# Local feed-forward layers: reciprocal deviation as a power on GpSimd, gelu's table kept on ScalarE

**Profiler page.** The page is one execution under the profiler, slowest core; times in us unless marked ns, Lnnn a source line. Parts: engine busy times, 40 slices in busy tenths (PEclk is TensorE's granted clock), DMA queues, the critical chain, the costliest instruction groups (busy, mean ns, idle before and its releaser), DMA issues. The chain is left out here.

```text
span 6618.3 us, 178451 instructions
## 1 busy us (share of the span) xinstructions
PE 5572.6 (84%) x75307; PEld 3144.6 (48%) x75696; DVE 4524.2 (68%) x6166; ACT 3526.8 (53%) x6654; POOL 2587.9 (39%) x1798
## 2 busy tenths in 40 slices
PE   8758998759879898988888885889889888888898
PEld 6324444223326465555555552333455555555554
DVE  4337654367748585968686765765878787868696
ACT  1223555216656565656565651556566666656565
POOL 3010000010017474747474651000666565757474
PEclk9879999869999899999999996999899999999999
DMA  0011110020103222323222222110332222223232
GB/s 12 10 46 26 26 26 7 4 49 16 16 33 79 67 73 68 76 69 76 69 72 73 69 76 59 20 17 1 89 84 62 83 65 80 70 76 76 69 76 75
DMA packets 207872, 353.84 MB, mean 53 GB/s; under 512 B 46740, under 2 KB 90644, under 8 KB 202932
## 3 DMA queue, kind: packets, MB, share of 16 engines
q1 hardware_dynamic: 205984, 338.66, 20.1%
q10 hardware_dynamic: 1080, 3.54, 0.3%
HBM read 110.68 MB, written 10.56 MB: 18 GB/s over the span
## 5 line engine op out<-in xcount | busy, mean ns | idle before, releaser
L1455 POOL TENSOR_TENSOR la_tm<-la_raw,l_tables 128x512 f32<-128x512 f32 x768 | 1146.2, 1493 | 951.8 <-ACT la_raw L1243 886.0
L939 ACT ACTIVATE ca_p<-ca_s 128x512 f32<-128x512 f32 (+3 forms) x1920 | 912.0, 533 | 931.0 <-PE ca_s L843 606.3
L962 DVE TENSOR_REDUCE ca_mx<-ca_a 128x1 f32<-128x1024 f32 (+7 forms) x1152 | 1013.1, 909 | 491.0 <-PE ca_a L843 300.3
L1121 PE MATMUL la_proj<-l_qkv,la_xs 128*128 128x512 f32 x2304 | 1194.0, 618 | 151.7 <-DMA la_xs<-l_xa 90.0
L1443 POOL TENSOR_TENSOR la_rp<-la_rp,la_tm 128x512 f32<-128x512 f32 x720 | 1032.4, 1444 | 16.2 <-DVE la_rp L1360 16.2
L1360 DVE TENSOR_TENSOR la_rp<-la_raw,l_tables 128x512 f32<-128x512 f32 x768 | 805.5, 1049 | 157.8 <-ACT la_raw L1243 157.5
L1013 POOL TENSOR_TENSOR l_tables<-l_tables,l_qk_scale 128x1024 f32<-128x1024 f32 x56 | 139.3, 2518 | 1668.7 <-ACTq L59 1181.2
L867 PE MATMUL ca_a<-ca_k,ca_q 128*128 128x512 bf16 (+3 forms) x1835 | 555.9, 368 | 224.6 <-DMA ca_q<-c_zero 85.5
L899 PE MATMUL ca_s<-ca_q,ca_k 128*128 128x512 bf16 (+3 forms) x1808 | 547.0, 351 | 53.6 <-DMA ca_q<-ca_mt 33.9
L1243 ACT ACTIVATE la_raw<-la_proj 128x512 f32<-128x512 f32 x768 | 477.8, 622 | 206.0 <-PE la_proj L1121 201.9
L1346 DVE TENSOR_TENSOR la_rp<-la_rp,la_rn 128x512 f32<-128x512 f32 x768 | 572.6, 805 | 9.1 <-ACT la_rn L1308 9.1
(11 more groups left out here) (233 smaller groups left out, 8704.3 us busy)
## 6 DMA issues: line engine op xcount, KB each, us to landing
la_vw<-l_vn SPq DMA_DIRECT2D x1152, 132.0 KB
la_vw<-l_vn SPq DMA_DIRECT2D x768, 66.0 KB
l_tables<-c_tables SPq DMA_DIRECT2D x14, 2048.0 KB, 11.3
l_qkv<-l_qkv SPq DMA_DIRECT2D x14, 1536.0 KB, 6.2
ca_q<-s_q SPq DMA_DIRECT2D x108, 128.0 KB
la_xs<-l_xa SPq DMA_DIRECT2D x384, 32.0 KB, 2.3
ca_k<-s_k SPq DMA_DIRECT2D x81, 128.0 KB
l_wo<-l_wo SPq DMA_DIRECT2D x14, 512.0 KB, 7.0
```

The costliest lines, as they stand in the source:

```text
L939: act.activation(pt[:, s % 3, h, off:GW], s_ps[:, k % 3, off:GW], ACT.Exp).then_inc(b_exp, 1)
L962: dve.tensor_reduce(mx[:, h, i, s:s + 1], a_ps[:, u % 2, 0:width], AX.X, ALU.max).then_inc(event_done, 1)
L1121: pe.matmul(proj[:, i % 2, :], xs[:, par, :], lw.qkv[:, i * GW:(i + 1) * GW], start=True, stop=True).then_inc(projected, 1)
L1455: m = pool.tensor_tensor(t, r, w.to_broadcast([P, 8, 2, LD // 2]), ALU.mult)
```

**Starting point.**

| what | value |
|---|---|
| time, median of 3 runs | 6599.19 us (6577.56 to 6606.92) |
| profiled execution, its own time | 6620.22 us |
| span of the profile | 6618.3 us |
| mean granted TensorE clock | 0.925 |
| TensorE matmul, busy | 5572.6 us (84%) |
| VectorE, busy | 4524.2 us (68%) |
| ScalarE, busy | 3526.8 us (53%) |
| GpSimd, busy | 2587.9 us (39%) |
| last feed-forward layer, first to last VectorE instruction | 6552.57 to 6609.52 us |

**Computes.**

```python
def ffn_layer(x, g, bln, W1, b1, W2, b2):
    mu = x.mean(-1, keepdims=True)
    var = ((x - mu) ** 2).mean(-1, keepdims=True)
    xn = (x - mu) / jnp.sqrt(var + 1e-05) * g + bln
    hg = xn @ W1 + b1
    a, gate = jnp.split(hg, 2, -1)          # 341 columns each
    return a * jax.nn.gelu(gate, approximate=False) @ W2 + b2
for i in range(6):
    x = attn_layer(shift_tokens(x), ...) + x
    x = ffn_layer(shift_tokens(x), ln_g[i], ln_b[i], W1[i], b1[i], W2[i], b2[i]) + x
```

**Change tried.** The Ln and Exp of ScalarE give way to one Identity of ScalarE, which adds epsilon and stores the variance in SBUF, and to one elementwise power with the exponent -0.5 on GpSimd. Gelu's table is loaded once for each layer, ahead of the groups. The stored variance gets two buffers. GpSimd computes its four powers in the layer first and scales the rotary tables after them.

```diff
--- before.py
+++ after.py
@@ -1480,7 +1480,7 @@
         xs = sb("lf_xs", [P, T])
         xc = sb("lf_centered", [P, 2, GW])
         sq = sb("lf_squares", [P, 2, GW])
-        lv = sb("lf_logvar", [P, GW])
+        lv = sb("lf_spread", [P, 2, GW])
         rs = sb("lf_rstd", [P, 2, GW])
         xn = sb("lf_xn", [P, 2, GW])
         gl = sb("lf_gl", [P, 2, GW])
@@ -1490,10 +1490,10 @@
         ap = ps("lf_a", [P, 2, GW])
         gp = ps("lf_g", [P, 2, GW])
         yp = ps("lf_y", [P, GW])
-        with phase(nc, "taken", "mean_ready", "centered", "squared", "var_ready", "log_ready", "rstd_ready",
+        with phase(nc, "taken", "mean_ready", "centered", "squared", "var_ready", "var_stored", "rstd_ready",
                    "normed", "scaled", "up", "gelu_done", "h_ready", "down", "added", "fetched",
                    "scaled_tables") as (
-                block, taken, mean_ready, centered, squared, var_ready, log_ready, rstd_ready, normed,
+                block, taken, mean_ready, centered, squared, var_ready, var_stored, rstd_ready, normed,
                 scaled, up, gelu_done, h_ready, down, added, fetched, scaled_tables):
             @block.sync
             def _(sp):
@@ -1502,6 +1502,15 @@
 
             @block.gpsimd
             def _(pool):
+                def rstd(g):
+                    pool.wait_ge(var_stored, g + 1)
+                    if g >= 2:
+                        pool.wait_ge(normed, g - 1)
+                    pool.tensor_tensor(rs[:, g % 2, :], lv[:, g % 2, :], c.v("minus_half").to_broadcast([P, GW]),
+                                       ALU.pow).then_inc(rstd_ready, 1)
+
+                for g in range(NG):
+                    rstd(g)
                 pool.wait_ge(fetched, 16 * ATTENTION_LOADS)
                 scale_tables(pool, lw, scaled_tables)
 
@@ -1520,7 +1529,7 @@
                         return
                     pe.wait_ge(squared, g + 1)
                     if g:
-                        pe.wait_ge(log_ready, g)
+                        pe.wait_ge(var_stored, g)
                     pe.matmul(var[:], c.mean_w[:], sq[:, g % 2, :], start=True, stop=True).then_inc(var_ready, 1)
 
                 def chunk(g, j):
@@ -1567,16 +1576,13 @@
                         act.wait_ge(var_ready, g - 1)
                     act.activation(sq[:, g % 2, :], xc[:, g % 2, :], ACT.Square).then_inc(squared, 1)
 
-                def rstd(g):
+                def store_var(g):
                     if g >= NG:
                         return
-                    act.preload_act_table_set("natural_log_exp_and_others")
                     act.wait_ge(var_ready, g + 1)
-                    act.activation(lv[:], var[:], ACT.Ln, bias=c.v("eps5")).then_inc(log_ready, 1)
-                    act.wait_ge(log_ready, g + 1)
                     if g >= 2:
-                        act.wait_ge(normed, g - 1)
-                    act.activation(rs[:, g % 2, :], lv[:], ACT.Exp, scale=-0.5).then_inc(rstd_ready, 1)
+                        act.wait_ge(rstd_ready, g - 1)
+                    act.activation(lv[:, g % 2, :], var[:], ACT.Identity, bias=c.v("eps5")).then_inc(var_stored, 1)
 
                 def gelu(g, j):
                     n, m = 3 * g + j, FF_ROWS[j]
@@ -1586,12 +1592,13 @@
                     act.activation(gl[0:m, n % 2, :], gp[0:m, n % 2, :], ACT.Gelu,
                                    bias=lw.vec[0:m, 3 + j:4 + j]).then_inc(gelu_done, 1)
 
+                act.preload_act_table_set("gelu_and_others")
                 square(0)
-                rstd(0)
+                store_var(0)
                 square(1)
                 for g in range(NG):
                     gelu(g, 0)
-                    rstd(g + 1)
+                    store_var(g + 1)
                     gelu(g, 1)
                     gelu(g, 2)
                     square(g + 2)
@@ -1786,7 +1793,7 @@
 
 VECTORS = ["a_ln1_s", "a_ln1_b", "a_ln2_s", "a_ln2_b", "a_b1", "a_b1_1", "a_b1_2", "a_b1_3", "a_b2",
            "b_g", "b_b", "c_g", "c_b"]
-SHAPE_VECTORS = ["eps5", "eps6", "ten_ln2", "k_before", "ch_sin", "ch_cos"]
+SHAPE_VECTORS = ["eps5", "eps6", "ten_ln2", "k_before", "minus_half", "ch_sin", "ch_cos"]
 
 
 def build(nc, io, out, part):
@@ -2039,6 +2046,7 @@
     cols = {
         "eps5": np.full(P, 1e-5), "eps6": np.full(P, 1e-6), "ten_ln2": np.full(P, 10 * np.log(2)),
         "k_before": np.tile(base ** (P // (WIN // 2)), 4),
+        "minus_half": np.full(P, -0.5),
         "ch_sin": np.sin(ch) * np.where(i < P // 2, -1, 1), "ch_cos": np.cos(ch),
     }
     k["c_svecs"] = np.stack([cols[n] for n in SHAPE_VECTORS], 1).astype(f)
```

**Effect.** The edit cost 58.9% of the run time.

The kernel after the change takes 10475.24 us (median of 4 runs, 10461.17 to 10494.43) against 6603.06 us for the kernel before on the same chip (median of 4). The ratio is 1.5889, with a 95% interval of 1.5844 to 1.5934: the change costs 3872 us, or 322.7 us for each of the twelve feed-forward layers.

The account below looks back on a forecast made before the run. TensorE was taken to pace the feed-forward layer, about 9.4 us of matmuls a group. Head 6.4, groups 3.6, 3 and 6.3, and clock 1 to 2 made 21 us a layer, 250 us for 12: 6840 us, within 6620 to 7250.

Parts of the forecast that it names:

- The price of the power, about 7 us: GpSimd's power in the variance-to-normalization chain: no row prices it; guessed as six multiplies of 1.26 us, about 7 us.
- The sum around that price: Each feed-forward layer: head later by 6.4 us, groups 1 to 3 by 3.6, 3 and 6.3, clock 1 to 2: 21 us.
- The removed table loads buy little: ScalarE, feed-forward layers: 96 removed loads of 1.28 us lie in its idle time; most of their 123 us buys nothing.
- A power as cheap as a multiply would end near 6575 us: Power of 1.3 to 2 us: head loses 1 us, group 1 gains 2 to 4, about 6575 us; faster had 0.10.
- The table scaling slows the last normalization by over 2 us: Group 3: table scaling starts right behind the last power and slows the normalization by over 2 us; group's loss 6.3 us.
- TensorE's clock, 1 to 2 us a layer: TensorE in each feed-forward layer: gaps lower its clock, costing 1 to 2 us.

**Why the prediction was right in its direction and wrong in its size.**

The main cause of the outcome is the elementwise power itself. On GpSimd one power of 128x512 takes 81.92 us, it stands in the place of a ScalarE Exp of 0.63 us, and it lies on the chain from the variance to the next matmuls, four times in each of twelve layers. With a multiply in its place (1.04 us, operands of the same shapes, the reciprocal deviation left out for a constant), and all else of the change kept, the kernel took 6579.71 us, against 10475.24 us with the power and 6602.10 us for the kernel before in the same comparison.

- **The price of the power, about 7 us: wrong, and this is the step that failed.** The prediction said that no row prices a power, took a multiply of 1.26 us, and guessed six multiplies. Measured, it is 81.92 us, 79 times the 1.04 us of the multiply. The Trainium skill, page "GPSIMD Engine Reference", section "Elementwise — side-by-side cycle accounting", gives 4497 ns for an add of 2048 columns; a quarter of it, an estimate of 1.1 us, agrees with the 1.04 us of the multiply. The power is far from that: 159.4 ns for each column, from pieces of 128 columns (20.72 us) and 384 columns (61.52 us). The range of the prediction, up to 7250 us, is 54 us a layer, which by the same sum allows the power about 15 us (21 + 4 x 8.3 = 54); nothing in the trace gave that bound, and the range should have reached much further up.
- **The sum around that price: right, group by group.** For a layer it had the head (the first normalization, behind which nothing is hidden) later by the power less 0.6 us, and 3.6, 3 and 6.3 us for groups 1 to 3 with a power of 7 us, all growing with the power, and 1 to 2 us for the clock: 21 us. With 81.92 us in place of 7 us the same sum is 21 + 4 x 74.9 = 320.6 us; measured are 322.7 us a layer. By groups it gives 81.3, 78.5, 77.9 and 81.2 us; in the last layer TensorE's wait rose by 81.3 us (from 2.75 to 84.09), 78.5 us (from 1.93 to 80.45), 77.9 us and 82.3 us (from none to 77.92 and 82.33). One slip is small: 250 us on 6599 us are 6849 us, and it wrote 6840 us.
- **The removed table loads buy little: right, but not because all of them are idle time.** The prediction counted 96 loads, 123 us; as one load for each layer stays, 84 go, 108 us of ScalarE time. With the multiply in place of the power the whole rest of the change, these loads and the moved table scaling together, was worth 22 us. In group 1 the loads do lie on the path: with all of them kept and only the table scaling held back, TensorE still waited 1.07 us there for a gate behind gelu's table load, and with the multiply and without the loads it did not wait. Over the twelve layers that wait for the gate was 9.6 us. What the loads alone cost was not run by itself.
- **A power as cheap as a multiply would end near 6575 us: right in the number, in part by luck.** With the multiply the kernel took 6579.71 us. The head of each layer was later by 0.45 us (a wait of 3.20 against 2.75 us), where the prediction had 1 us for this case, and the wait of 1.93 us in group 1 went, as it said. But it left out that the moved table scaling brings a wait of 1.88 us in group 3. The waits of a layer came out level (10.0 against 10.1 us), and the gain lay in faster matmuls (43.3 against 45.8 us a layer).
- **The table scaling slows the last normalization by over 2 us: right in its mechanism.** With the multiply its two instructions took 2.77 + 2.45 us in the last group against 0.69 + 0.55 us in the others, 4.0 us more, while VectorE and GpSimd both worked on operands in SBUF. The Trainium skill, page "SBUF — State Buffer", section "Who interferes with whom", says that a VectorE instruction with two SBUF inputs contends with a GpSimd instruction that reads SBUF, that one in a two-port mode contends with GpSimd too, and that the one that comes second fully blocks. The slowed normalization agrees: 2.45 us is about the 2.36 us of one scaling instruction (the median in the kernel before).
- **A running power does not hold the normalization back.** With two powers of 20.8 us at the start of each layer, into a tile that nothing reads, and the Exp kept on ScalarE, the normalization ran at 0.69 and 0.55 us beside them and the kernel took 6564.51 us, less than the kernel before. So the 3872 us were lost by waiting for the result and not by contention.
- **TensorE's clock, 1 to 2 us a layer: too low, and small all the same.** The granted clock of the last layer was 0.57 after and 0.82 before. The matmuls of a layer took 49.9 against 45.8 us in the mean, 4.1 us of the 322.7 us.

**What to carry to other kernels.**

Price an operation that no row shows before it is put on a chain: one instruction beside the work, into a tile that nobody reads, shows its duration in the trace. One instruction can cost far more than another on operands of the same shapes: here a power cost 159 ns for each column, in all as much as 79 multiplies, with 64 as with 128 partitions, so values that all partitions repeat cost the full price. And table loads that mostly fall into an engine's idle time are a weak reason to move work: with 84 of 96 loads of 1.28 us gone, the change without its power gave 22 us, while one wait that held the table scaling back gave 55 us with all loads kept. The two together were not run. Last, compare matmul time as well as waits: of those 55 us about 20 were shorter waits of TensorE and about 35 the same matmuls at a higher granted clock.

**What the runs showed of the hardware that was not expected.**

- The power on GpSimd costs 159.4 ns for a column with 128 or with 64 partitions (81.93 and 81.91 us for 512 columns), with a broadcast exponent or a full tile (81.93 and 82.14 us), and about the same on a constant of 1/128 as on real variances (20.78 and 20.72 us for 128 columns).
- Two GpSimd instructions of the same kind, two inputs and one output in SBUF, behave differently beside VectorE. A scaling multiply of 2.36 us stretches a normalization instruction of 0.55 us to 2.45 us; a power of 20.8 us leaves it at 0.55 us. By the section "Who interferes with whom" of the Trainium skill's page "SBUF — State Buffer", the instruction that comes second fully blocks. That does not hold for the power in these runs; the measurement decides. Why it does not was not tried.
- Holding the table scaling back behind the last normalization, one wait in the program, took the kernel before from 6601.62 to 6546.93 us (ratio 0.9922, 0.9895 to 0.9949). Work on an engine that is idle for 61% of the time was slowing the chain of another. Two thirds of the gain are matmul time: 513.9 us in the twelve layers against 549.0 us, at a granted clock of 0.90 against 0.82 in the last of them.
- A switch of ScalarE's table costs 1.31 us from the end of a gelu (6578.42) to the start of the Ln behind it (6579.73) in the kernel before. The Trainium skill, page "ScalarE: Activation LUTs", section "What ACT_TABLE_LOAD costs", gives 1283 ns for the load, which the trace shows too, and about 2.66 us with a drain; the drain is not seen here, and the measurement decides. The rows:

```profile
6577.73 0.69 ACT L1586 ACTIVATE lf_gl<-lf_g,l_vec 128x512 f32<-128x512 f32 x1 [2.44 <-PE lf_a L1535]
...
6578.43 1.28 ACT L1573 ACT_TABLE_LOAD   x1
...
6579.73 0.69 ACT L1575 ACTIVATE lf_logvar<-lf_var,svecs 128x512 f32<-128x512 f32 x1
```
